# A graph-attention kernel: the head step as a loop over eight pairs, the scaling on VectorE alone, the score columns beside W

### Which function is being tuned?

```python
h = jnp.maximum(_layernorm(x, axis=-1), 0.0)          # x: 6144 x 512
# W: 8 heads x 512 x 64; a1, a2: 8 x 64; adj: 6144 x 6144, about 1% ones
hh = jnp.einsum('ni,hif->hnf', h, W)
s1 = jnp.einsum('hnf,hf->hn', hh, a1)
s2 = jnp.einsum('hnf,hf->hn', hh, a2)
scores = jax.nn.leaky_relu(s1[:, :, None] + s2[:, None, :], negative_slope=0.2)
scores = jnp.where(adj[None] > 0, scores, NEG_BIG)
att = jax.nn.softmax(scores, axis=-1)
out = jnp.einsum('hnm,hmf->hnf', att, hh)
out = jnp.transpose(out, (1, 0, 2)).reshape(6144, 512)
result = x + jax.nn.elu(out)
```

### What was edited?

There are three parts. In the head stage TensorE takes every pair bank by bank, and its code is an outer loop over steps that holds one group of eight pairs and an inner loop, run twice, over eight more; only the first pair of a step waits for the sums, and only the last pair's banks finish one after another. In stage 3 VectorE does GpSimd's multiplications and subtractions as well. In stage 1 W's 512 columns become two halves of 256 with 8 score columns beside each, so two 264-column matmuls take the place of one of 512 and one of 16, and ScalarE copies the scores out instead of VectorE.

```diff
@@ head stage, TensorE
-            def step(s):
...
-                for k in range(FIRST):
-                    wait_for(0, k)
-                for t in range(BT):
-                    pe.wait_ge(sums_ready, BT // 2 * s + t // 2 + 1)
-                    own(nc.tensor, "pe")
-                    for k in range(FIRST):
-                        for e in range(2):
-                            last = products(k, e, t, k == 0 and e == 0, False)
-                last.then_inc(pair_done, FIRST)
-                pairs(0, range(FIRST, UG))
-                with pe.Fori(1, G - 1) as g:
-                    pairs(g, range(UG))
-                pairs(G - 1, range(UG - LAST))
...
-            with pe.Fori(0, NS // 2) as i:
-                for odd in range(2):
-                    step(2 * i + odd)
+            def pair(s, g, k, opens):
+                now = UG * (G * s + g) + k
+                if k % CH == 0:
+                    pe.wait_ge(parts_ready[k // CH], 16 * (G * s + g + 1))
+                pe.wait_ge(b_ready, now + 1)
+                pe.wait_ge(c_ready, RING + now + 1)
+                own(nc.tensor, "pe")
                 for t in range(BT):
+                    if opens and t % 2 == 0:
+                        pe.wait_ge(sums_ready, BT // 2 * s + t // 2 + 1)
+                        own(nc.tensor, "pe")
+                    for e in range(2):
+                        for which, of in enumerate((b8, c8)):
+                            last = nc.tensor.matmul(
+                                bank[t][:, which * HALF:(which + 1) * HALF], of[:, k % RING, t * P:(t + 1) * P, e],
+                                parts[:, k // CH, k % CH, e, which, :], start=opens and e == 0 and which == 0,
+                                stop=False, skip_group_check=True)
+                    if t < BT - 1 and t % 2 == 1:
                         last.then_inc(banks_done, 1)
+                last.then_inc(pair_done, 1)
+
+            with pe.Fori(0, NS) as s:
+                for k in range(UG):
+                    pair(s, 0, k, k == 0)
+                with pe.Fori(1, G) as g:
+                    for k in range(UG):
+                        pair(s, g, k, False)
@@ head stage, VectorE, take_sums
-                        dve.wait_ge(banks_done, (BT - 1) * n + 2 * j + 2)
+                        dve.wait_ge(banks_done, (BT // 2 - 1) * (NU * (n + 1) - 1) + j + 1)
@@ stage 3: the GpSimd block is gone; VectorE
                 def scale(u, k):
+                    nc.vector.tensor_tensor(f_scaled[:, k % 3], hx[:, bass.ds(2 * u, 2)], factor(fm, u),
+                                            ALU.mult).then_inc(scaled_ready[1], 1)
                     nc.vector.tensor_tensor(e_scaled[:, k % 2], hx[:, bass.ds(2 * u, 2)], factor(em, u),
                                             ALU.mult).then_inc(scaled_ready[0], 1)
+                def take_low(u, k):
+                    dve.wait_ge(high_ready[1], u + 1)
+                    own(nc.vector, "dve")
+                    nc.vector.tensor_tensor(part(k, 1, 1), f_scaled[:, k % 3], part(k, 1, 0), ALU.subtract).then_inc(
+                        f_low, 1)
+                    dve.wait_ge(high_ready[0], u + 1)
+                    own(nc.vector, "dve")
+                    nc.vector.tensor_tensor(part(k, 0, 1), e_scaled[:, k % 2], part(k, 0, 0), ALU.subtract).then_inc(
+                        e_low, 1)
@@ stage 1, TensorE
-                                last_s = nc.tensor.matmul(bank[4][:, e * 2 * H:(e + 1) * 2 * H],
-                                                          hn_t[:, k % 2, c, e, :], v_sb[:, c, :], start=(c == 0),
-                                                          stop=(c == KC - 1), skip_group_check=True)
-                                last = nc.tensor.matmul(bank[2 + e][:, :], hn_t[:, k % 2, c, e, :], w_sb[:, c, :],
-                                                        start=(c == 0), stop=(c == KC - 1))
+                                for half in range(2):
+                                    last = nc.tensor.matmul(bank[2 + 2 * e + half][:, 0:WIDE], hn_t[:, k % 2, c, e, :],
+                                                            w_sb[:, c, half, :], start=(c == 0), stop=(c == KC - 1))
@@ stage 1, ScalarE, copy_h
+                    nc.scalar.copy(s_all[:, bass.ds(2 * n + e, 1), :].rearrange("p t (a h) -> p (t a) h", a=2),
+                                   banks[:, 2 + 2 * e:4 + 2 * e, HF // 2:WIDE]).then_inc(s_copied, 1)
```

More of the change, by code:

```diff
@@ L38, in gat_kernel @@
     PI = 6
+    WIDE = HF // 2 + H
     HALF = 2 * FE
@@ L111, in gat_kernel @@
         hn_t, at = carve(scratch, at, (2, KC, 2, P), f32, 4)
-        w_sb, at = carve(scratch, at, (KC, HF), f32, 4)
-        v_sb, at = carve(scratch, at, (KC, 2 * H), f32, 4)
+        w_sb, at = carve(scratch, at, (KC, 2, WIDE), f32, 4)
         ones_at = at
@@ L211, in gat_kernel @@
             h_copied = sem1("h_copied")
-            s_psum = sem1("s_psum")
             s_copied = sem1("s_copied")
@@ L241, in load_w @@
                 def load_w(c):
-                    sp.dma_start(w_sb[:, c, :].rearrange("p (h f) -> p h f", f=F),
-                                 w[:, c * P:(c + 1) * P, :].rearrange("h p f -> p h f")).then_inc(w_loaded[c], 16)
+                    for half in range(2):
+                        sp.dma_start(w_sb[:, c, half, 0:HF // 2].rearrange("p (h f) -> p h f", f=F),
+                                     w[half * (H // 2):(half + 1) * (H // 2), c * P:(c + 1) * P, :].rearrange(
+                                         "h p f -> p h f")).then_inc(w_loaded[c], 16)
                 sp.dma_start(a_b[:, 0, :], a1.rearrange("h f -> (h f)").partition_broadcast(P)).then_inc(a_loaded, 16)
@@ L310, in _ @@
                 nc.vector.sem_inc(hnt_dve, 1)
-                nc.vector.sem_inc(s_copied, 1)
                 nc.vector.sem_inc(tile1_moved, 16)
@@ L315, in make_v @@
                 def make_v(c):
-                    dve.wait_ge(w_loaded[c], 16)
+                    dve.wait_ge(w_loaded[c], 32)
                     for a in range(2):
@@ L321, in make_v @@
                             dve.wait_ge(wa_summed, m - 1)
-                        nc.vector.tensor_tensor(wa[:, a, :], w_sb[:, c, :], a_b[:, a, :], ALU.mult).then_inc(
-                            wa_ready, 1)
+                        nc.vector.tensor_tensor(
+                            wa[:, a, :].rearrange("p (b f) -> p b f", b=2), w_sb[:, c, :, 0:HF // 2],
+                            a_b[:, a, :].rearrange("p (b f) -> p b f", b=2), ALU.mult).then_inc(wa_ready, 1)
                         dve.wait_ge(wa_ready, m + 1)
-                        nc.vector.tensor_reduce(v_sb[:, c, a * H:(a + 1) * H], wa[:, a, :].rearrange(
+                        nc.vector.tensor_reduce(w_sb[:, c, a, HF // 2:WIDE], wa[:, a, :].rearrange(
                             "p (h f) -> p h f", f=F), AX.X, ALU.add).then_inc(wa_summed, 1)
@@ L364, in pairs @@
                             copy_hnt(*following(i, k))
-                        dve.wait_ge(s_psum, n + 1)
-                        nc.vector.tensor_copy(s_all[:, bass.ds(2 * n, 2), :], bank[4][:, 0:4 * H].rearrange(
-                            "p (e a) -> p e a", e=2)).then_inc(s_copied, 1)
                 dve.wait_ge(a_loaded, 32)
@@ L388, in _ @@
                 nc.scalar.sem_inc(h_copied, 2)
+                nc.scalar.sem_inc(s_copied, 2)
                 act.wait_ge(consts, 4)
@@ L408, in copy_h @@
                     act.wait_ge(h_psum, 4 + 2 * n + e + 1)
-                    nc.scalar.copy(hx[:, bass.ds(2 * n + e, 1), :, 0:F].rearrange("p t h f -> p (t h) f"),
-                                   bank[2 + e][:, :].rearrange("p (h f) -> p h f", f=F)).then_inc(h_copied, 1)
+                    nc.scalar.copy(hx[:, bass.ds(2 * n + e, 1), :, 0:F].rearrange("p t (b h) f -> p (t b) h f", b=2),
+                                   banks[:, 2 + 2 * e:4 + 2 * e, 0:HF // 2].rearrange("p b (h f) -> p b h f", f=F)
+                                   ).then_inc(h_copied, 1)
+                    nc.scalar.copy(s_all[:, bass.ds(2 * n + e, 1), :].rearrange("p t (a h) -> p (t a) h", a=2),
+                                   banks[:, 2 + 2 * e:4 + 2 * e, HF // 2:WIDE]).then_inc(s_copied, 1)
                 def pairs(i, final):
@@ L422, in square_w @@
                 def square_w(c):
-                    act.wait_ge(w_loaded[c], 16)
-                    nc.scalar.activation(w_sq[:, c, :], w_sb[:, c, :], ACT.Square, bias=zero_col[:, 0:1]).then_inc(
-                        w_squared, 1)
+                    act.wait_ge(w_loaded[c], 32)
+                    nc.scalar.activation(w_sq[:, c, :].rearrange("p (b f) -> p b f", b=2), w_sb[:, c, :, 0:HF // 2],
+                                         ACT.Square, bias=zero_col[:, 0:1]).then_inc(w_squared, 1)
                 square_w(0)
@@ L456, in pairs @@
                         pe.wait_ge(hnt_act, n + 2)
-                        pe.wait_ge(s_copied, n + 1)
```

(66 more changed lines are left out.)

### What does the profiler show before the change?

How to read it: one execution, slowest core, us unless ns; L and a number is a source line. 1 busy time by engine, 2 the same in 40 slices (tenths; PEclk the granted TensorE clock), 3 DMA queues, 4 the chain that set the end, 5 groups by cost and what they waited for, 6 DMA issues and landing times.

```text
span 2853.2 us, 101309 instructions
## 1 busy us (share of the span) xinstructions
PE 2453.9 (86%) x37842; PEld 2334.7 (82%) x37842; DVE 2432.1 (85%) x3869; ACT 2280.7 (80%) x2272; POOL 182.2 (6%) x142
## 2 busy tenths in 40 slices
PE   7996008989889989988988989899899899999997
PEld 4553008989889989988988989899899899999997
DVE  4444898999889889888988988998899898889887
ACT  3333339898889889888988988988898898989996
POOL 1221760000000000000000000000000000000000
PEclk9998558999999999999999999999999999999998
DMA  5554467565566555557555575555666564332222
GB/s 173 188 177 150 149 205 206 147 164 155 139 158 215 154 150 156 152 151 221 154 140 155 155 207 162 164 149 147 158 214 155 155 171 121 110 103 85 81 73 76
DMA packets 389994, 438.45 MB, mean 154 GB/s; under 512 B 164721, under 2 KB 337137, under 8 KB 389617
## 3 DMA queue, kind: packets, MB, share of 16 engines
q1 hardware_dynamic: 382704, 407.22, 50.9%
q0 software_dynamic: 6912, 25.17, 2.3%
HBM read 356.25 MB, written 38.34 MB: 138 GB/s over the span
## 4 chain that ended last, share of the span: by engine, by line
PE 30%; issue 21%; ACT 17%; DVE 15%; DVEq 3%; DMA 2%; ACTq 1%; POOL 0%; SPq 0%; POOLq 0%
PE banks L1021 30%; ACT arena L831 15%; DVE arena L884 5%; DVE arena L878 3%; DVE scratch L638 2%; DVE arena L864 2%; DMA arena<-parts_dram 1%; DVEq L878 1%; DVE scratch L672 1%; DVE adj_bytes L638 1%; ACT scratch L839 1%; ACT scratch L840 1%; DVE scratch L914 1%; ACTq L831 1%; DVEq L901 0%
## 5 line engine op out<-in xcount | busy, mean ns | idle before, releaser
L1021 PE MATMUL banks<-arena 128*128 128x130 f16 x36864 | 2209.3, 223 | 353.1 <-DVE arena L884 207.0
L1021 PEld LDWEIGHTS banks<-arena 128*128 128x128 fp8e5 x36864 | 2196.3, 99 | 367.4 <-issue 366.4
L831 ACT ACTIVATE arena<-arena,neg_s 128x1024 int8 (+1 forms) x1968 | 2079.8, 1139 | 273.0 <-DVE arena L884 256.2
L878 DVE SCALAR_TENSOR_TENSOR arena<-arena,pattern 128x512 int32<-128x512 int32 x1152 | 859.4, 746 | 212.3 <-PE banks L1021 188.4
L884 DVE SCALAR_TENSOR_TENSOR arena<-arena 128x512 int32<-128x512 int32 x1152 | 788.4, 684 | 0.0
L864 DVE TENSOR_SCALAR arena<-arena,neg_s 128x1024 uint8 (+1 forms) x336 | 251.9, 750 | 0.0
L466 PE MATMUL banks<-scratch 128*128 128x512 f32 x384 | 208.3, 634 | 0.0
L182 DVE TENSOR_SCALAR mask<-adj_bytes 128x1024 uint8<-128x1024 int32 x285 | 193.9, 687 | 6.3 <-DMA arena<-mask 3.8
L1077 POOL DMA_DIRECT2D out<-scratch x24 | 14.7, 618 | 2339.5 <-DVE scratch L955 2339.4
L901 DVE TENSOR_TENSOR arena<-banks,coef 128x520 f32<-128x520 f32 x192 | 128.5, 695 | 12.9 <-issue 8.0
L463 PEld LDWEIGHTS banks<-scratch 128*128 128x128 f32 x384 | 70.8, 190 | 83.1 <-issue 81.9
(11 more groups left out here) (78 smaller groups left out, 583.3 us busy)
## 6 DMA issues: line engine op xcount, KB each, us to landing
arena<-parts_dram SPq DMA_DIRECT2D x288, 520.0 KB, 4.0
adj_bytes<-in_adj SPq DMA_DIRECT2D x285, 512.0 KB, 4.7
arena<-s1t_dram SPq DMA_DIRECT2D x48, 512.0 KB, 4.1
parts_dram<-scratch SPq DMA_DIRECT2D x16, 1040.0 KB, 5.0
scratch<-in_x SPq DMA_DIRECT2D x24, 512.0 KB, 5.4
scratch<-in_x POOLq DMA_DIRECT2D x24, 512.0 KB, 8.2
out<-scratch POOLq DMA_DIRECT2D x24, 512.0 KB, 6.5
parts_dram<-adj_bytes SPq DMA_DIRECT2D x8, 1040.0 KB, 4.9
```

Source lines behind the costliest of these rows:

```text
L831: nc.scalar.activation(cmps[:, k % RING, :, e], s1b[:, bass.ds(s & 1, 1), :].rearrange("p a n -> p (a n)"), ACT.Sign, bias=neg_s2[:, 2 * k ...
L878: nc.vector.scalar_tensor_tensor(out=b32[:, slot, :], in0=cmp32[:, slot, :], scalar=pattern32[:, bass.ds(k * H + (s & (H - 1)), 1)], in1=a ...
L1021: last = nc.tensor.matmul(bank[t][:, which * HALF:(which + 1) * HALF], of[:, k % RING, t * P:(t + 1) * P, e], parts[:, k // CH, k % CH, e, ...
```

### What were the times without the change?

| | |
|---|---|
| median of 3 runs | 2870.54 us (2861.88 to 2879.25) |
| profiled execution, its time | 2854.78 us |
| its span in the profile | 2853.2 us |
| TensorE matmul, busy | 2453.9 us (86%) |
| VectorE, busy | 2432.1 us (85%) |
| ScalarE, busy | 2280.7 us (80%) |
| GpSimd, busy | 182.2 us (6%) |
| chain that ended last, by engine | PE 30%, issue 21%, ACT 17%, DVE 15% |
| mean granted TensorE clock | 0.935 |

### What happened to the run time?

The kernel now needs 8.4% less time.

The changed kernel takes 2626.7 us (2623.59 to 2630.73, four runs) against 2866.21 us, a ratio of 0.9164 with a 95% interval of 0.912 to 0.9208: 8.4% faster, and below the forecast's range. The profiled execution took 2624.56 us with a span of 2623.0 us. The granted TensorE clock is 0.966 over the span, and in the head stage 1.00 against 0.96.

A forecast was written before the change was run, and what follows sets the result against it. The prediction took VectorE's 46.0 us a head-stage step to bind, about 47.4 with waits. Its terms summed as 2870 - 128 - 16 - 12 = 2714, say 2720 us, range 2670 to 2870.

The forecast's parts named there:

- The main cause: Head stage, TensorE: instructions arrive late in a body of 1536 matmuls; with shorter loops the 6.13 and 4.30 us gaps go.
- The slow matmuls: Head stage, TensorE: matmuls behind each gap, 59 in 5.59 us and 50 in 5.57, read as late instructions, expected to go.
- The rival: Head stage: each taken branch stalls whatever the body's length, two a step, giving 3130 us; chance of slower 0.19.
- The head stage: 48 steps of 768 matmuls: 128 us saved over 40 steps and 16 over the last 8.
- the first 40 steps: Head stage: VectorE's 46.0 us binds, about 47.4 with waits, saving 3.2 us a step, 128 us.
- the last 8, without masks: Head stage, last 8 steps, without masks: about 2 us saved each, 16 us.
- The opening on sums hides behind VectorE's work: Head stage, a step's first pair: its wait for the sums hides behind VectorE's work; no us figure given.
- Stage 1: zero: Stage 1: two 264-column products cost what a 512 and a 16 did, so zero gain.
- The scaling stage: Stage 3, VectorE: four operations of 1.23 us a unit against some 5.5 now, saving 24 x 0.5 = 12 us.

### Why the prediction had the main mechanism right and the size wrong

**The main cause was named: TensorE's loop body was too long to stay, and every pass had to bring its code in again.** The trace before showed gaps of 4 to 7 us ahead of each pass over two steps, in 11 of the 24 passes a second one of 1.4 to 4.8 us some 900 matmuls later, slow matmuls behind them, and 5.93 MB of instruction transfers; after the change there are 0.13 MB and no such gaps. Two single edits show that it is the length and not the order of the matmuls. With the old order and only one step in the body instead of two, the kernel fell from 2859.55 to 2664.99 us and transfers to 0.16 MB. With the new order and two steps written out in the body, it rose from 2626.7 to 2795.86 us and transfers to 5.93 MB; the gap ahead of each pass came back, the second one in only 4 passes.

**The slow matmuls were read as late code as well, and there the clock is the nearer cause.** TensorE's granted clock was 1.00 (2.4 GHz) up to a gap of 6.13 us, fell to 0.50 (1.2 GHz) while the engine stood still, and rose again among the matmuls that followed. At 0.50, 38 matmuls took 4.00 us, some 105 ns each; at 1.00, 523 took 30.00 us, 57 ns each. The forecast that they would go with the gaps held all the same: after the change the granted clock from 1000 to 2000 us was 1.00, before it 0.96.

The Trainium skill, "Runtime: NRT & Kernel Launch", section "Instruction fetch mechanics", gives TensorE's instruction memory as 2048 instructions; the traces agree as far as they go, since a body of 1536 matmuls and loads (plus waits) stays and one of 3072 does not. The same section says that a branch stalls when its target lies outside a window of two pages, pages of 256 instructions; here TensorE's branch back over one step, 1536 matmuls and loads, cost 0.17 us, and the measurement decides.

**The rival, that any taken branch stalls (3130 us), was wrong.** With one step in the body there are twice as many branches as before, and 0.17 us is lost ahead of a pass. The changed kernel branches more often still, and in a stretch of two whole steps its only idle time is one wait of 0.4 us a step, for VectorE.

**The head stage is the term that missed by most, 36 us: its gain was put at 144 us and measured 180.1.** A step was put at 47.4 us, VectorE's 46.0 plus 1.4 us of waits for which no row stood; measured, a step in which VectorE makes masks takes 46.1 us, and VectorE is busy for 988 of 1000 us. So the first 40 steps saved some 164 us and not 128, and the last 8, without masks, the 16 that were forecast. The stage fell from 2394.6 to 2214.5 us. With the old order in a one-step body, and stages 1 and 3 as before, it took 2203.1 us: with the gaps gone, 137.8 us of idle time and 53.7 us of matmul time went, and the granted clock in the stage rose from 0.96 to 1.00.

**"The opening on sums hides behind VectorE's work" held.** That step held that the wait for the sums of the step before, which now falls on a step's first pair alone, costs no time of its own. With only the head stage changed, steps with masks take 46.0 us, against 46.1 with the old order and one step in the body. Where TensorE binds, in the steps without masks, the new order costs about 0.9 us a step.

**"Stage 1: zero" is the step that failed in kind.** It held that two 264-column products cost what one of 512 columns and one of 16 did, and gave no row for it. A straight line through those two, 0.94 us and 0.14 us from start to start, does give 0.54 us for 264 columns, and so no gain. Measured, a 264-column product takes 0.456 us, the four matmuls of a chunk (128 of the 512 inner elements) 0.91 in place of 1.08, and stage 1 ended 30.1 us earlier. With the scores put back as a product of their own beside halves of 256 columns, a chunk took 1.09 us again and the kernel 2645.78 us, 19.1 more. So the time of the narrow product is no point on a line of columns; by the spacing of the loads it is weight loads that its 16 columns do not cover, which is argued and not tried apart. The Trainium skill, "TensorE: Matmul & The Clock Gate", section "LDWEIGHTS (loading the stationary operand)", gives a load's time as its columns / 1.2 ns, which makes an estimate of 107 ns for 128 columns. The trace agrees in the spacing: one load begins 0.11 us after another, though each is recorded as lasting 0.19.

**The scaling stage was sized too small as well, 12 us forecast, 20.4 measured up to the head stage's first matmul.** The unit (two products and two subtractions) came out close to what was computed, four operations of 1.24 us in 5.06 us instead of some 5.5. The 1.23 us that the prediction read as VectorE's time beside no GpSimd operation came from a row (311.76) that GpSimd's next product overlaps from 312.12 on; the changed kernel, without GpSimd there, shows 1.24, so the size was right. What was left out is the stage's start: GpSimd's first multiplication began at 290.87 us, 6.8 us after VectorE's at 284.06, and VectorE stood still for 8.45 us behind the ScalarE cast that needed it; now the first is VectorE's own.

**The sum.** 156 us were forecast (144 + 12 + 0) and 230.6 measured (180.1 + 20.4 + 30.1) in the profiled executions. Of the 75 us between them stage 1 is 30, the head stage 36 and the scaling stage 8. The range's low end of 2670 us lay 43 us above the result: each of the three terms was too small, and the range allowed for no error in that direction beyond 50 us. The head stage or stage 1 alone would not have taken the sum of 2714 us below that end; together they did.

### What carries over to other kernels?

A gap put down to issue at the same place of every pass of a long loop may be code arriving late, as it was here: look at the row of instruction transfers (5.93 MB against 0.13), and shorten the body before reordering its work. Where matmuls behind a gap are slow, read the granted clock of that stretch before naming a second cause. When all engines are close to full and one stall is taken out, the next floor is the busiest engine's own time, so an allowance for waits needs a row of its own. A narrow matmul can cost far more than its columns: here 512 columns and 16 as two products took 1.08 us, and the same columns as two products of 264, with the same weights, 0.91.

### What did the runs show of the hardware that was not expected?

Code that comes late costs more than its gaps: with one step in the body in place of two, and the old order kept, matmul time fell by 53.7 us beside the 137.8 us of idle time. The granted clock goes with that: 0.50 behind a gap (some 105 ns a matmul, against 57 at 1.00), and in the head stage 0.96 with the gaps and 1.00 without. Four matmuls in a row into one bank came out about 1 ns dearer each, 59.2 ns against 58.1 for the order that changes bank after two; why was not tried. How long a body may be between one step and two before it has to be fetched again was not tried either.
